# Basis loads in 2 KB pieces, and relation weights read back in one transfer each

### What does this kernel compute?

```python
def rgcn_gate_layer(x, row, col, edge_type, basis, att, gate_w, root, bias):
    w = jnp.einsum('rb,bio->rio', att, basis)      # (2, 512, 512) from (30, 512, 512)
    x_j = x[col]
    msgs = []
    for r in range(2):
        gate = jax.nn.sigmoid(x_j @ gate_w[r, :, 0])
        msgs.append(gate[:, None] * x_j @ w[r])
    msg = jnp.where((edge_type == 0)[:, None], msgs[0], msgs[1])
    agg = jax.ops.segment_sum(msg, row, num_segments=x.shape[0])
    return agg + x @ root + bias
```

### What was edited?

The basis tile of a load used to hold, on partition i of each base, 4 neighbouring rows (8 KB in one piece); it now holds rows i, 16 + i, 32 + i and 48 + i, brought by four transfers of 96 pieces of 2 KB, each of 16 neighbouring rows per base. `att_z` has its columns in the order (row, relation) instead of (relation, row), so a block of `rel_w` holds rows in natural order, the two relations alternating. A relation's weights are then read back in one transfer of 512 pieces of 2 KB instead of eight transfers of 64. For the second relational layer the three readbacks are no longer issued together ahead of the adjacency tiles, but one behind each of the first three.

```diff
-        att_z = [m(f"att_z{l}", [GP, NBG, R, GROUP_I]) for l in range(2)]
+        att_z = [m(f"att_z{l}", [GP, NBG, GROUP_I, R]) for l in range(2)]
...
             def load_r(l, n):
                 if n == R:
-                    sp.dma_start(wr_raw[n][:], (root1, root2)[l].rearrange("(c p) d -> p c d", p=128)).then_inc(rel_in[n], 16)
+                    rows = (root1, root2)[l].rearrange("(c p) d -> p c d", p=128)
                 else:
-                    for k in range(D // GR):
-                        p0 = GR * (k % 2)
-                        sp.dma_start(wr_raw[n][p0:p0 + GR, k // 2, :],
-                                     rel_w[l, k, :, :].rearrange("(j r i) d -> r i j d", j=4, r=R)[n]).then_inc(rel_in[n], 16)
+                    rows = rel_w[l, :, :, :].rearrange("k (m r) d -> r (k m) d", r=R)[n].rearrange("(c p) d -> p c d", p=128)
+                sp.dma_start(wr_raw[n][:], rows).then_inc(rel_in[n], 16)
...
                 rows = (basis1, basis2)[l].rearrange("(b g) a d -> g b a d", g=NBG)[g][:, GR * k:GR * (k + 1), :]
-                sp.dma_start(basis_t[n % RING][:], rows.rearrange("b (i j) d -> i b (j d)", j=4)).then_inc(basis_in[n % RING], 16)
+                for j in range(4):
+                    sp.dma_start(basis_t[n % RING][:, j, :], rows[:, GROUP_I * j:GROUP_I * (j + 1), :].rearrange("b i d -> i b d"))\
+                        .then_inc(basis_in[n % RING], 16)
...
                 sp.wait_ge(r_mm_ps, 3 * NT * (l + 1))
-                if l == 0:
-                    for n in range(3):
-                        load_r(1, n)
                 for t in range(NT):
                     n = NT * l + t
                     if n + 2 < 2 * NT:
                         sp.wait_ge(r_adj_lo, n + 1)
                         load_adj(n + 2)
+                    if n < 3:
+                        load_r(1, n)
...
-                        pool.tensor_tensor(att_z[l][:, :, r, :], att_rows[l][:, r, :].unsqueeze(2).to_broadcast([GP, NBG, GROUP_I]),
+                        pool.tensor_tensor(att_z[l][:, :, :, r], att_rows[l][:, r, :].unsqueeze(2).to_broadcast([GP, NBG, GROUP_I]),
...
-                    pe.wait_ge(basis_in[load % RING], 16 * (load // RING + 1))
+                    pe.wait_ge(basis_in[load % RING], 64 * (load // RING + 1))
...
-                                       att_z[n // (NW // 2)][:, g, :, :].rearrange("p r i -> p (r i)"),
+                                       att_z[n // (NW // 2)][:, g, :, :].rearrange("p i r -> p (i r)"),
...
-                act.wait_ge(rel_in[n], 16 * (l + 1) * (D // GR if n < R else 1))
+                act.wait_ge(rel_in[n], 16 * (l + 1))
```

### Where does the old version spend its time?

One profiled execution on the slowest core, in us unless ns is written; L12 is line 12 of the kernel. 1 busy time (PEld: TensorE's weight loads), 2 busy tenths in 40 slices (PEclk: granted clock), 3 DMA queues, 4 the chain that ended last, 5 costly groups with the idle time before them and its releaser, 6 DMA issues.

```text
span 2350.8 us, 36257 instructions
## 1 busy us (share of the span) xinstructions
PE 2202.4 (94%) x13797; PEld 1899.8 (81%) x13797; DVE 1593.8 (68%) x3322; ACT 1119.3 (48%) x1806; POOL 546.2 (23%) x401
## 2 busy tenths in 40 slices
PE   2889968999999999999999999999999999999998
PEld 1456647899988889988888998898899888877887
DVE  9989986478776458877646887763787774244233
ACT  5146652377743347763335775233677533222321
POOL 6000000066510026650003663000566200000000
PEclk9899978999999999999999999999999999999999
DMA  9899963111031011003102003111110421062034
GB/s 253 220 250 253 274 203 123 44 31 44 1 113 66 21 52 44 22 37 101 52 20 65 22 23 98 64 37 31 44 44 1 134 73 29 17 103 43 1 69 105
DMA packets 110945, 189.56 MB, mean 81 GB/s; under 512 B 57893, under 2 KB 58341, under 8 KB 103099
## 3 DMA queue, kind: packets, MB, share of 16 engines
q1 hardware_dynamic: 106776, 180.47, 28.9%
q10 hardware_dynamic: 4003, 6.79, 1.1%
HBM read 155.16 MB, written 32.07 MB: 80 GB/s over the span
## 4 chain that ended last, share of the span: by engine, by line
PE 75%; DVE 11%; issue 5%; ACT 5%; DMA 2%; DVEq 1%; SPq 1%; POOL 0%; ACTq 0%; POOLq 0%
PE PS L1043 10%; PE PS L1071 9%; PE PS L962 6%; PE PS L964 6%; PE PS L963 6%; PE PS L1057 6%; PE PS L948 5%; PE PS L952 4%; PE PS L949 4%; PE PS L1199 4%; PE PS L1209 4%; PE PS L859 3%; PE PS L812 2%; ACT prob L1433 1%; DMA basis_t<-in_L_gnn_basis_dram 1%
## 5 line engine op out<-in xcount | busy, mean ns | idle before, releaser
L793 POOL TENSOR_SCALAR prob<-prob,inv_den 125x1000 f32<-125x1000 f32 x160 | 444.5, 2778 | 0.0
L781 POOL TENSOR_TENSOR rstd<-var_eps,neg_half 125x2 f32<-125x2 f32 x45 | 35.4, 787 | 907.1 <-DVE var_eps L1596 907.1
L1433 ACT ACTIVATE prob<-prob,neg_max 125x1254 f32<-125x1254 f32 x160 | 215.5, 1347 | 56.9 <-DVE neg_max L1936 56.7
L1931 DVE CUSTOM_DVE_ANT_0 prob<-PS,sbias 125x1254 f32<-125x1254 f32 x160 | 233.0, 1456 | 11.0 <-issue 8.4
L1071 PE MATMUL PS<-pT_hi,v_hi 125*128 125x250 f32 x800 | 236.0, 295 | 0.0
L1950 DVE TENSOR_TENSOR pT_lo<-PS,pT_hi 125x1000 fp32r<-125x1000 f32 x160 | 191.1, 1194 | 51.2 <-ACT pT_hi L1450 51.2
L1071 PE MATMUL PS<-pT_lo,v_hi 125*128 125x250 f32 x800 | 224.1, 280 | 0.0
L1071 PE MATMUL PS<-pT_hi,v_lo 125*128 125x250 f32 x800 | 222.3, 278 | 0.0
L1057 PE MATMUL PS<-ident,prob 125*125 125x125 f32 x1600 | 201.7, 273 | 5.6 <-DVE pT_lo L1953 5.5
L1057 PEld LDWEIGHTS PS<-ident,prob 125*125 125x125 f32 x1600 | 196.1, 189 | 12.6 <-issue 7.6
L1448 ACT ACTIVATE pT_hi<-PS 125x1000 fp32r<-125x1000 f32 x160 | 161.8, 1011 | 82.7 <-PE PS L1057 82.7
(11 more groups left out here) (330 smaller groups left out, 5628.2 us busy)
## 6 DMA issues: line engine op xcount, KB each, us to landing
basis_t<-in_L_gnn_basis_dram SPq DMA_DIRECT2D x80, 768.0 KB, 12.5
sbias<-score_bias SPq DMA_DIRECT2D x40, 548.6 KB
adj<-adj SPq DMA_DIRECT2D x20, 546.9 KB
w_lo_raw<-in_L_gnn_m_w_dram SPq DMA_DIRECT2D x8, 1024.0 KB, 6.5
score_bias<-biases SPq DMA_DIRECT2D x10, 548.6 KB
adj<-count SPq DMA_DIRECT2D x10, 546.9 KB
xc<-x_lat SPq DMA_DIRECT2D x12, 448.0 KB
x_first<-x_lat SPq DMA_DIRECT2D x10, 448.0 KB
```

Source lines behind the costliest of these rows:

```text
L793: pool.tensor_scalar(prob[u % 3][:, 0:SPLIT], prob[u % 3][:, 0:SPLIT], inv_den[0:T, u % 4:u % 4 + 1], None, ALU.mult)\
L1433: act.activation(prob[u % 3][:], prob[u % 3][:], ACT.Exp, bias=neg_max[0:T, u % 4:u % 4 + 1], accum_out=den[0:T, u % 4:u % 4 + 1]).then_in ...
L1931: v.tensor_tensor_reduce(prob[u % 3][:].rearrange("p (j s) -> p j s", j=3), PS[0:T, 0:3, 0:SB], sbias[p % 2][a][:].rearrange("p (j s) -> p ...
```

### What were the times without the change?

| what | us |
|---|---|
| time, median of 3 runs (2347.6 to 2351.25) | 2348.47 |
| time of the profiled execution | 2352.55 |
| its span | 2350.8 |
| TensorE busy in the span | 2202.4 (94%) |
| VectorE busy in the span | 1593.8 (68%) |
| ScalarE busy in the span | 1119.3 (48%) |
| TensorE's waits for basis transfers (17.2 on weight loads, 10.4 on matmuls) | 27.6 |
| one basis issue on the queue of SyncE, median | 0.56 |
| one adjacency issue on that queue, median | 1.02 |
| VectorE busy from 134 to 190 us, in the counting | 52.28 of 56 |
| two counting groups and one basis load, TensorE's rhythm | 3.6 |
| TensorE's idle time ahead of the third adjacency tile, which waited for `adj_hi` | 5.35 |

### Faster or slower?

New time over old: 0.9969, so close to no change.

The changed kernel took 2343.16 us, the median of 8 runs (2341.67 to 2345.89), against 2351.74 us for the kernel before in 8 runs (2347.6 to 2354.43). The ratio on record is 0.9969, with a 95% interval of 0.9960 to 0.9978 (the two medians alone give 0.9964): faster by 0.3%, about half of the forecast 0.6%. The profiled execution of the changed kernel took 2341.91 us, with a span of 2340.1 us.

What follows compares the result with a forecast made beforehand. The prediction took the set-up to wait for basis data (TensorE 27.6 us), with VectorE limiting what comes back; 8 + 5.35 + 0.6 us gave 2348.5 - 14 = 2334.5 us, range 2321 to 2344.

Steps and rivals of the forecast that it cites:

- Last stage: Last layer: with the third adjacency tile's issue first, TensorE's 5.35 us of standing before that tile go.
- Set-up: Sorting and counting: of VectorE's 13 us of idle time, about 8 come back with faster basis transfers.
- The loads themselves: Basis loads: with 2 KB pieces instead of 8 KB, a load shrinks from 3.1 us to near 2 us.
- Readbacks under other work: Earlier readbacks of relation weights, under other work: 0 to 1 us gained, 0.6 in the sum.
- A number met by luck: Basis loads: if 2 KB pieces are no faster, the time is about 2343 us.
- The danger named: Counting: quarter transfers take about 1.0 us to issue, some 49 loads lose 0.5 us each, 2368 us; slower 0.07.

### Why was the forecast right in direction and twice too large?

**The main cause is one late transfer in the last stage.** In the kernel before, SyncE issued seventeen readback transfers of relation weights (from 2050.49 to 2062.0 us) ahead of the third adjacency tile. TensorE then stood 5.35 us for that tile, and the next twenty matmuls took 6.39 us where other groups take 4.82, since the granted clock was 0.73 after the gap. Moving the readbacks behind the tiles, and nothing else, brought the kernel from 2353.86 to 2344.63 us, a ratio of 0.9964 (0.9951 to 0.9977); the whole change gave 0.9969 (0.9960 to 0.9978).

**Last stage: 5.35 us forecast, right in mechanism and too small.** The forecast read the gap correctly and expected all of it back. It left out the slower clock behind the gap; with it the late tile cost 7.1 us in the trace of the kernel before. In the traces of two other kernels that kept the late tile it cost 9.6 and 9.8 us. By the times the term is 8.5 us (5.4 to 11.5). The repaired order isn't the only cure: with the readbacks ahead again, but as three transfers and with the 2 KB basis loads, the gap was 1.17 us and the ratio 0.9962.

**Set-up: 8 us forecast, 1.6 us measured, and this is the step that failed.** The forecast took 27.6 us of TensorE's waits for basis data, saw rightly that VectorE paces the sort, and then expected about 8 of VectorE's 13 idle us back. With the 2 KB basis loads alone the kernel took 2351.36 us against 2353.86, a ratio of 0.9993 (0.9985 to 1.0002), between 3.5 us gained and 0.5 us lost. Four things were behind it:

- VectorE's idle time was read from one trace, and much of it was of that execution alone. From 82 to 190 us VectorE was idle for 13.1 us there, in another execution of the same set-up code for 7.2 us, and with 2 KB loads for 5.1 to 5.2 us in three traces. The loads were good for 8 us of idle time against the first trace and for 2 us against the second.
- The same holds for the end of the counting: 311.9 us in the first trace, 307.1 us in the second, 306.0 us with the 2 KB loads alone. A term of 8 us in a stretch that varies by 5 us from one execution to the next can't be taken from one trace.
- There was nothing more to win in the sort. From the third batch of the sort to the start of the counting it took 70.5 and 65.4 us with the old loads, 62.8 to 62.9 us with 2 KB pieces, and 62.9 us with three quarters of the basis traffic taken away. Then a little was lost again: the counting took some 178.6 us instead of 176.9 and 177.2, with seven waits of about 0.3 us for VectorE's one-hot tiles where the old loads had one and two.
- The 27.6 us add two queues of TensorE that stood at the same moments (17.2 us of weight loads, 10.4 us of matmuls). The matmuls, which do the work, had 10.4 us to give back in the first trace and 6.8 us in the second.

**The loads themselves: near 2 us forecast, 2.6 us measured.** The saturated stretch went from 258 to 302 GB/s (262 to 270 in another execution with the old loads), so 786 KB went from 3.0 to 2.6 us. That the piece size did it, and not the number of transfers, is likely: with three quarters of the traffic taken away each load is a single transfer of 2 KB pieces, and 78 to 92 GB/s at a DMA share of 0.25 to 0.32 make, scaled to a share of 1, an estimate of 288 to 312 GB/s. But the forecast carried over the 395 GB/s of a weight load, which has the same pieces on 128 partitions instead of 96. What holds the rest back wasn't tried.

**Readbacks under other work: 0.6 us forecast.** The readbacks of the first relational layer were not isolated by any run.

**A number met by luck.** The forecast also said that the time would be about 2343 us if 2 KB pieces were no faster. The measured 2343.16 us is that number, but the pieces were faster (302 against 258 GB/s), and the forecast counted from 2348.5 us, the median of three runs, where eight runs gave 2351.74.

**The danger named: too many issues.** The fear was 1.0 us for each quarter transfer, and a counting stretch bound by issuing. From 67.97 us on, 220 basis issues took 176.16 us, waits included: 3.2 us for a load of four, under the 3.6 us in which the counting uses one. The DMA share in counting (140 to 300 us) fell from 1.00 to 0.81, and no wait for basis data stands in the counting.

**What stays open.** With three quarters of the basis traffic taken away the kernel was at 0.9973 (0.9962 to 0.9984), some 5 us below the basis part alone. The traces show 1.4 us of it at the end of the counting, and no more. A single trace can't settle such a rest: from the end of the counting to the first aggregation, three kernels with the same code there took 1738.4, 1740.4 and 1742.1 us. The two parts measured alone (8.5 and 1.6 us) also add up to more than the whole (7.3 us), within their intervals. And the 1.6 us come from a kernel that kept the late tile, whose cost differed between traces (7.1 to 9.8 us), so they are the set-up's share only as far as that difference evens out over the runs.

### What carries over to other kernels?

Look at what stands ahead of the transfer that the bottleneck engine will need next: a queue that issued seventeen small transfers first asked for it 11.7 us after the stage began instead of 2.9, though none of them is slow and none is needed soon. Put the urgent transfer first, or merge the others into few; here either one was enough. Add up the waits of one queue of an engine only, since two queues of it can stand for the same transfer. A wait of the busiest engine is worth only what the next engine behind it leaves free, and in a stretch with several close limits two traces of the same code should be compared before a term is read from one.

### What was not expected of the hardware?

**A gap costs more than its length, and not always the same.** TensorE's clock stayed at 2.4 GHz over a gap of 1.17 us and was in the mean 0.73 of that behind one of 5.35 us; the late tile with that gap cost 7.1 us, and one with a gap of 6.72 us in another kernel's trace 9.8 us. At the turn to the second relational layer every kernel leaves TensorE idle for 1.83 us (8.17 of 10 or 18.17 of 20 us busy in the windows), and there the clock varied from one execution to the next. Windows for TensorE (stretch, length, busy, granted clock, DMA share, GB/s), the kernel with three quarters of the basis traffic taken away:

```profile
2150.00:2160.00 10.00, 8.17 (x33) 0.83 0.01 2
```

The kernel before:

```profile
2150.00:2160.00 10.00, 8.17 (x40) 1.00 0.01 2
```

With nearly the same work around the turn, which lies 0.6 us later in the first, seven matmuls fewer stand in the same 8.17 us. Such a turn is worth about 3 us: from the third tile's start to the second layer's first aggregation it is 2244.90 - 2066.16 = 178.74 us in the kernel with only the readbacks moved behind the tiles (clock 0.85 around the turn) and 2241.02 - 2065.37 = 175.65 us in the changed kernel (1.00).

**VectorE stands still under GpSimd's work.** Sixteen one-hot instructions of the sort take 2.97 us as a rule. In the changed kernel's time line of VectorE the first sixteen took 17.31 us, since the last of them, with the instruction behind it, stood until 59.17 us:

```profile
41.86 17.31 DVE L1673 TENSOR_SCALAR chunk_hot<-chunk_no,pos_c 128x196 f16<-128x196 f16 x16
44.73 14.44 DVE L1677 TENSOR_TENSOR place_hot<-edge,slot_no 128x2048 f16<-128x2048 f16 x1
59.21 1.22 DVE L1680 TENSOR_TENSOR src_place<-place_hot,edge 128x2048 f16<-128x2048 f16 x1
```

GpSimd's time line of the same kernel:

```profile
43.16 5.45 POOL L758 TENSOR_TENSOR z<-z,z 16x1250 f32<-16x1250 f32 x1 [11.94 <-ACT z L1299]
48.57 10.54 POOL L772 MEMSET count<- 125x12540 f32 x1
```

VectorE went on at 59.2 us, when GpSimd's fill of the counting table ended. In the kernel before it had got one whole batch through first, and its third batch began at 64.53 us against 67.90 us in the changed kernel. The kernel with the readbacks put back ahead as three transfers, whose set-up code is that of the changed kernel, began its third batch at 64.48 us and its counting at 127.3 us instead of 130.8. These 3.4 us of chance lie in a stretch that VectorE paces, and are one reason why the set-up varies. The Trainium skill, page "SBUF — State Buffer", section "Who interferes with whom", says that VectorE in its two-port modes and GpSimd share one pair of ports, and that whoever issues first keeps the other out for the whole instruction. The stop agrees with that in its end, 0.06 us after GpSimd's fill (59.11 and 59.17 us); but about half of the sixteen had ended while GpSimd's earlier instruction, from 43.16 us on, was already running, and whether these instructions ran in such a mode no row shows.
